# Small matmuls of 128 output rows given as four column strips of 32 rows, in an attention and feed-forward kernel

### Which function is being tuned?

```python
# x is (4, 1024, 128), 16 heads of 8, float32
xn = layernorm(x)
q, k, v = split(xn @ Wqkv.T + bqkv)            # q and k are then normed by head
attn = softmax(q @ k.T / sqrt(8)) @ v
s = attn @ Wproj.T + bproj
h = silu(xn @ (w_gate / 127).T) * (xn @ (w_up / 127).T)      # 384 hidden columns
out = x + s * silu(h @ (w_down / 127).T)
```

### What does the change do?

Each qkv, projection or down piece of the loop (and the four projection pieces behind it) goes through a new helper, which gives it as four matmuls. Each takes 32 of the 128 stationary columns, the same moving tile, and writes 32 of the 128 output partitions. The gate and up pieces, which are of 128x512 in another float type, and the matmuls ahead of the loop stay as they are.

```diff
+            def strips(out, weights, moving, start=True, stop=True):
+
+                for a in range(0, P, VW):
+                    last = nc.tensor.matmul(out[a:a + VW, :], weights[:, a:a + VW], moving, start=start, stop=stop)
+                return last
+
...
                 elif name == "qkv":
                     if arg == 0 and piece == 0:
                         pe.wait_ge(xT_ready, i + 1)
-                    last = qkv(i + 2, arg, misc_ap, slice(piece * D, (piece + 1) * D))
+                    some = slice(piece * D, (piece + 1) * D)
+                    last = strips(misc[:, some], xT_ring[:, (i + 2) % XT_SLOTS, arg * P:(arg + 1) * P], wqkv[:, some])
                 elif name == "proj":
                     if piece == 0:
                         pe.wait_ge(attn_ready, i)
-                    last = projected(piece)
+                    last = strips(misc[:, piece * D:(piece + 1) * D], attnT[:, piece * P:(piece + 1) * P], wproj[:])
                 elif name == "down":
                     t, c = piece // HC, piece % HC
-                    last = nc.tensor.matmul(misc[:, t * D:(t + 1) * D], gate[:, c, t * P:(t + 1) * P],
-                                            w_ffn[:, 2, c * D:(c + 1) * D], start=c == 0, stop=c == HC - 1)
+                    last = strips(misc[:, t * D:(t + 1) * D], gate[:, c, t * P:(t + 1) * P],
+                                  w_ffn[:, 2, c * D:(c + 1) * D], start=c == 0, stop=c == HC - 1)
```

### What does the profiler show before the change?

The page is one execution under the profiler, slowest core; times in us unless marked ns, Lnnn a source line. Parts: engine busy times, 40 slices in busy tenths (PEclk is TensorE's granted clock), DMA queues, the critical chain, the costliest instruction groups (busy, mean ns, idle before and its releaser), DMA issues.

```text
span 542.6 us, 10244 instructions
## 1 busy us (share of the span) xinstructions
PE 513.1 (95%) x3658; PEld 179.8 (33%) x3658; DVE 331.4 (61%) x921; ACT 505.4 (93%) x573; POOL 61.0 (11%) x181
## 2 busy tenths in 40 slices
PE   8888999999999999999999999999999999899993
PEld 5422333333333333333233333333232233222321
DVE  5786864777767688667877688655736520315022
ACT  1789999999999999999999999999999999999991
POOL 4300001200401010011301010000400000000000
PEclk9989999999999999999999999999999999999996
DMA  8065300012452012030342212020241300000000
GB/s 232 7 218 192 116 21 2 21 70 87 137 194 78 21 40 98 21 118 1 92 143 72 85 40 98 22 108 10 59 176 60 116 21 21 21 0 21 1 2 22
DMA packets 27577, 38.78 MB, mean 71 GB/s; under 512 B 2434, under 2 KB 11523, under 8 KB 27523
## 3 DMA queue, kind: packets, MB, share of 16 engines
q1 hardware_dynamic: 25936, 36.97, 20.6%
q10 hardware_dynamic: 1586, 1.13, 0.7%
HBM read 19.21 MB, written 18.87 MB: 70 GB/s over the span
## 4 chain that ended last, share of the span: by engine, by line
PE 39%; ACT 30%; issue 21%; DVE 7%; DVEq 1%; ACTq 0%; DMA 0%
ACT probs L967 28%; PE heads_o L840 18%; PE scores L823 8%; PE misc L685 4%; PE misc L694 3%; PE misc L652 1%; PE scores L767 1%; PE misc L700 1%; DVE post_room L1244 1%; DVE full L1088 1%; ACT tanh_y L902 1%; DVE tanh_gate L1191 1%; DVE gate L1198 1%; DVE joined_x L1249 1%; DVE post_room L1238 1%
## 5 line engine op out<-in xcount | busy, mean ns | idle before, releaser
L967 ACT ACTIVATE probs<-scores 128x1024 f32<-128x1024 f32 x512 | 481.5, 1043 | 10.1 <-PE scores L823 5.9
L840 PE MATMUL heads_o<-probs,v_ring 128*32 128x512 f32 x2048 | 273.6, 606 | 8.3 <-ACT probs L967 5.6
L823 PE MATMUL scores<-q_ring,k_ring 32*128 32x512 f32 x1024 | 130.1, 497 | 5.8 <-ACT probs L967 4.8
L823 PEld LDWEIGHTS scores<-q_ring,k_ring 32*128 32x128 f32 x1024 | 49.2, 181 | 221.0 <-ACT probs L967 179.1
L840 PEld LDWEIGHTS heads_o<-probs,v_ring 128*32 128x32 f32 x2048 | 41.1, 108 | 56.8 <-ACT probs L967 29.3
L1223 DVE STREAM_TRANSPOSE heads_t<-heads_o 128x512 f32<-128x512 f32 x32 | 23.0, 717 | 55.1 <-PE heads_o L840 54.9
L685 PE MATMUL misc<-w_ffn,gate 128*128 128x128 f32 x192 | 40.0, 312 | 0.7 <-DVE gate L1198 0.7
L652 PE MATMUL misc<-wqkv,xT_ring 128*128 128x128 f32 (+1 forms) x146 | 33.9, 323 | 0.8 <-DVEq L1094 0.8
L578 POOL COPY v_ring<-v_all 128x32 f32<-128x32 f32 x128 | 24.9, 248 | 70.0 <-PE heads_o L840 60.8
L685 PEld LDWEIGHTS misc<-w_ffn,gate 128*128 128x128 f32 x192 | 26.6, 189 | 18.0 <-issue 16.9
L1088 DVE STREAM_TRANSPOSE full<-b_sq 32x128 f32<-32x128 f32 x96 | 29.0, 303 | 1.9 <-POOL b_sq L572 0.2
(11 more groups left out here) (141 smaller groups left out, 315.2 us busy)
## 6 DMA issues: line engine op xcount, KB each, us to landing
q_ring<-q_rows SPq DMA_DIRECT2D x31, 256.0 KB, 3.0
k_ring<-k_rows SPq DMA_DIRECT2D x30, 256.0 KB, 3.4
k_rows<-a_parts SPq DMA_DIRECT2D x8, 512.0 KB, 3.9
q_rows<-a_parts SPq DMA_DIRECT2D x8, 512.0 KB, 3.9
k_rows<-b_parts SPq DMA_DIRECT2D x8, 512.0 KB, 3.4
q_rows<-b_parts SPq DMA_DIRECT2D x8, 512.0 KB, 3.8
x_all<-in_x SPq DMA_DIRECT2D x8, 256.0 KB, 6.5
out<-joined_x SPq DMA_DIRECT2D x8, 256.0 KB, 2.3
```

What stands on the lines that cost most here:

```text
L823: last = nc.tensor.matmul(scores[:, (g + j // 2) % SRING, j % 2, :], k_ring[rows, q, t * P:(t + 1) * P].bitcast(F32R), q_ring[rows, q, :]. ...
L840: last = nc.tensor.matmul(heads_o[j * VW:(j + 1) * VW, :], v_ring[:, q, t, j, :], probs[:, (2 * n + j // 2) % PRING, j % 2, :], start=t == ...
L967: nc.scalar.activation(probs[:, g % PRING, :, :], scores[:, (i * GROUPS + g) % SRING, :, :], ACT.Exp, scale=SCORE_SCALE).then_inc(probs_re ...
```

### How long did it take before?

| | |
|---|---|
| time, median of 3 runs | 545.87 us (545.56 to 545.89) |
| the profiled execution's own time | 544.42 us |
| its span in the profile | 542.6 us |
| TensorE matmuls busy | 513.1 us (95%) |
| TensorE weight loads busy | 179.8 us (33%) |
| ScalarE busy | 505.4 us (93%) |
| VectorE busy | 331.4 us (61%) |
| mean granted TensorE clock | 0.989 of full speed |

### What was expected?

TensorE was taken to set the pace in steps with pieces, with ScalarE close behind as the next limit; gains of 4 us and 2 to 3 us, cut to about half, 3 us, gave 542.8 us, between 539.8 and 546.6.

### Faster or slower?

New time over old: 0.987, so faster.

The changed kernel takes 539.27 us, the median of four runs (535.99 to 539.39), against 545.71 us for the kernel before (545.50 to 545.89); the ratio is 0.987, with a 95% interval of 0.984 to 0.990. It is faster by 6.4 us.

A forecast was written before the change was run, and what follows sets the result against it.

The forecast's parts named there:

- The streaming costs the same: In the loop's pieces: four strips side by side stream in the same time; a step's second piece costs 0.22 us, two passes.
- the feared opposite: Sixteen loads and matmuls of a piece don't overlap, 0.1 us more each, 15 us over some 150 steps; slower, chance 0.21.
- 0.1 us less in each step: Loop steps with qkv, projection or down pieces: TensorE estimated to need 0.1 us less in each.
- the open weight load: At a step's first piece: the exposed load, 0.19 us for 128 columns, 0.107 us for 32, is what can shrink.
- 44 steps with two pieces carry the larger part: Loop steps with two such pieces: up to 0.1 us each, 4 us; about 108 with one: 2 to 3 us.
- ScalarE becomes the limit and takes half: In the loop: ScalarE, at 1.83 us a step and busy 62.33 to over 64.1 of 65 us, leaves about half, 3 us.
- the sum before halving: Loop gain before ScalarE's limit: 4 us from steps with two pieces plus 2 to 3 us from those with one.

### Why was the prediction wrong?

Forecast were 542.8 us, within 539.8 to 546.6, and faster with a chance of 0.56. The direction held and the size did not: the time fell by 6.4 us where 2.9 us were forecast, to half a microsecond below the range.

**The main cause of the measured outcome.** The kernel got 6.4 us faster because a piece in strips has the array shape of the weighing of V behind it, so that TensorE needs up to 0.2 us less in a step with pieces. Before, a 128x128 piece stood between two matmuls of other shapes, the scores in four row tiles and the weighing of V in four column tiles. The piece's first weight load lay open, and V began only about 0.1 us after the piece's last pass had streamed. In strips the piece has V's shape: its open load is shorter, and V's loads and passes follow without a gap. With two pieces, TensorE needs 1.432 us from the pieces' start to the next scores where it needed 1.637 us. Over the 152 steps with such pieces 0.2 us each would be some 30 us, by estimate. The loop, counted from its sixth step on, lost 8.7 of its 492.5 us, because no step gets shorter than ScalarE's two exponentials allow, 1.81 us, and the usual step took 1.86 us before; in every eighth step V also waits for VectorE. The records of a step with two pieces in either kernel (start and duration in us, first of a group alone) show where the 0.2 us lay:

```
before                                  changed
63.100 0.186 piece 1, first load        63.246 0.106 piece 1, first load
63.102 0.377 piece 1, first pass        63.248 0.297 piece 1, first pass
63.315 0.275 piece 1, second pass       63.381 0.272 piece 1, second pass
63.427 0.275 piece 2, first pass        63.490 0.273 piece 2, first pass
63.538 0.275 piece 2, second pass       63.600 0.272 piece 2, second pass
63.742 0.106 V, first weight load       63.601 0.110 V, first weight load
63.743 0.617 V, first pass              63.709 0.592 V, first pass
64.197 0.592 V, second pass             64.138 0.592 V, second pass
```

A pass follows the one before after 0.11 us in either kernel. The first pass of the first piece takes 0.21 us up to the second before and 0.13 us after, which is 0.08 us for the load (186 ns at 128 columns, 106 ns at 32). From the last pass of the pieces to V it is 0.204 us before and 0.109 us after, and V's own first pass is another 0.025 us shorter, because its loads run at 63.601 under passes still in flight. 0.08 + 0.095 + 0.025 is the whole 0.2 us. The Trainium skill, page TensorEngine Tiling (Array Packing), section Key Properties, says that "Changing tiling mode (not just tile) drains the TensorE". The trace agrees and gives the price here: about 0.1 us for a change, and 0.12 us with the load that doesn't start ahead of it. That the array ran empty is not in the records; they show V's first load and first pass starting late.

**The streaming costs the same: right.** The prediction had four strips side by side stream in the time of one full piece. The second piece of a step took 0.22 us more than one before, and 0.21 to 0.22 us in strips. That four strips side by side don't get in each other's way was right too, and the feared opposite, a piece 0.1 us longer because its sixteen loads and matmuls run in a row, didn't come: the four matmuls of a pass start within 0.02 us of each other.

**0.1 us less in each step: the step that failed.** The forecast was up to 0.1 us for each of the 44 steps with two pieces, 4 us in all; 30 of them gave 0.22 us each, 6.7 us. The prediction took the open weight load for all that could shrink (0.19 us down to 0.107 us). That term was right and measured 0.08 us. It left out the change of shape between piece and V, which is worth 0.12 us and was in the same rows: 0.64 us for two pieces whose four passes stream in 4 x 0.11 = 0.44 us leaves 0.2 us, more than the 0.08 us of the load. Two runs isolate the term. With two strips of 64 rows in place of four of 32, which shorten the load to 133 ns but keep a shape other than V's, a step with one piece shortened by 0.05 us only (0.418 to 0.369 us), and the kernel took 542.96 us. With strips in only the second piece of a step, so that the change of shape fell between the pieces, the kernel took 545.87 us, the same as the kernel before (545.57 us).

**44 steps with two pieces carry the larger part: right in kind.** With strips only in those steps the kernel took 540.42 us, and the loop gained 5.4 of the 8.7 us. The other 3.3 us came when the 108 steps with one piece had strips too, for which 2 to 3 us were forecast. Of the 44 steps, 14 gave nothing. The ten with projection pieces and four with qkv pieces take 2.33 to 2.35 us in both kernels, since ScalarE does a tanh in them; with the projection back in full matmuls the loop took 484.0 us, against 483.8 us with all pieces in strips.

**ScalarE becomes the limit and takes half: the cap was right, the discount wrong.** The prediction added up 6 to 7 us and halved it to 3 us. Usual steps went to ScalarE's pace, 1.81 to 1.84 us, and stayed there. The cap shows in the series: the first 0.05 us saved in a step (strips of 64) gave 4.5 us in the loop behind the first five steps, the full 0.2 us gave 8.7 us. But the halving rested on ScalarE's busy time alone: 62.3 and 62.8 us busy of 65 in two windows and over 64.1 us later were read as little room, and it finished one to three more instructions in each of the three windows from 60 to 255 us afterwards. That the sum before halving, 6 to 7 us, lies at the measured 6.4 us is luck: a term that was too small by half met losses at the two ends of the kernel that nobody had forecast (3.7 us in the profiled execution).

### What carries over to other kernels?

Where small matmuls stand between matmuls of another array shape, count the changes of shape in a step as well as the passes: here one change cost about 0.12 us with the load behind it, a little more than a 128x128 float32 pass (0.11 us). A full 128-column stationary tile can be given as four 32-column strips for the same streaming time, so small matmuls can be put in the shape of a neighbour; it must be all of them between two neighbours, since a full piece left ahead of a piece in strips kept the whole cost (0.66 us to V; the other order was not run). When two engines run level, read how many instructions the limiting one finishes in a window and the pitch of its starts; its busy time hides short waits.

### What did the runs show of the hardware that was not expected?

The two ends of the kernel, up to the sixth step and behind the last exponential, differ by up to 3.9 us between the six profiles, and a good part of that goes with the granted TensorE clock. Two windows of the first 60 us, of the changed kernel and then of the kernel with the projection in full matmuls; the clock is the third number from the end:

```profile
0.00:60.00 60.00, 52.36 (x262) 23.17 (x266) 41.62 (x144) 40.91 (x61) 12.74 (x49) 0.91 0.51 164
```

```profile
0.00:60.00 60.00, 51.86 (x270) 22.56 (x270) 42.31 (x146) 41.42 (x62) 12.89 (x49) 0.97 0.50 164
```

In the changed kernel's profiled execution the clock fell to its lower level, 1.2 GHz, for 10.2 us around the first weighings, and in the other one, as in the kernel before, for 3.4 us, by the trace's record of the clock. From the profile of the kernel before to that of the change the ends grew by 3.7 us, of which 2.2 us lie ahead of the sixth step. Timeline of TensorE there, changed kernel first:

```profile
30.49 1.93 PE L847 MATMUL heads_o<-probs,v_ring 128*32 128x512 f32 x8 [0.21 <-ACT probs L974]
...
33.08 1.93 PE L847 MATMUL heads_o<-probs,v_ring 128*32 128x512 f32 x8
```

```profile
30.52 1.53 PE L847 MATMUL heads_o<-probs,v_ring 128*32 128x512 f32 x8 [0.50 <-ACT probs L974]
...
32.72 1.88 PE L847 MATMUL heads_o<-probs,v_ring 128*32 128x512 f32 x8
```

A weighing takes 1.93 us at the lower level and 1.06 us at the higher; those of 1.53 and 1.88 us lie partly in each. The program is the same up to there in both kernels, as no piece in strips comes before the sixteenth step, and yet the clock fell at 25.7 us in the changed kernel, ahead of the last transposes and the first scores, and at 31.0 us in the other, during the first weighing. At the end, the same goes for the last projection: its four pieces end 4.68 us behind the last exponential with the projection in full matmuls, 4.74 us with strips of 64, and 5.5 to 5.6 us in the other four kernels' profiles. In the first two the clock fell 5.4 and 4.4 us behind the last exponential, in the other four after 2.7 to 3.7 us, so that the pieces ran at the lower level. Behind the output's store there is a second source of spread: SyncE's next instruction came 3.5 us after its last wait in the profiles of the change and of the kernel with strips only in steps with two pieces, and 1.9 us after it in the other four; why is not shown. Mean clocks of 0.980 to 0.992 were seen over all the runs, of 0.981 to 0.988 in the four of the change. Whether the change shifts the odds of the lower clock at the ends, or the four runs happened to fall so, is open; one of the four took 535.99 us.
